# Attention pooling of a recommender tower: the second group summed in two parts, and a new order of the first two groups

## What was changed

The second group (`j == 1`) is handled in two parts: fields 0 to 14 (`FRONT` = 3 batches) with a maximum of their own, and fields 15 to 24 with the maximum over all. Between them the PSUM sums of the front are multiplied by exp(maximum of the front minus maximum over all). Each gather has a semaphore of its own. On VectorE the first group's maximum stands after field 0 of the second, and its weights after fields 1, 2, 5, 6 and 8. On ScalarE the folded copies and the scaled units stand ahead of and between the first group's absolute sums.

```diff
@@ -117,6 +117,8 @@
 BATCHES = SLOTS // GN
 EW = E + 2
 STS = 2
+
+HALVED, FRONT = 1, 3
 LK = 10
@@ -361,9 +363,9 @@
         absum = room[:, 2 * E + 12 * FP:2 * E + 14 * FP].rearrange("p (a n) -> p a n", a=2)
         padrow = room[:, 2 * E + 14 * FP:2 * E + 15 * FP]
         padded = sb("padded", [P, FP], I32)
-        nm = sb("nm", [P, 2])
-        swap = sb("swap", [P, 2])
-        nmax = sb("nmax", [P, 2])
+        extremes = sb("extremes", [P, 4, 2])
+        nm, swap, nmax, nmax_front = (extremes[:, n, :] for n in range(4))
+        shrink = side
         rden = sb("rden", [P, 2])
         q_sb = sb("q_sb", [P, E])
         qT = sb("qT", [ECH, EC, 2, P])
@@ -389,7 +391,7 @@
         s_v = sem("v_loaded")
         s_wa = sem("early_weights_loaded")
         s_top = sem("top_weights_loaded")
-        s_gat = [sem(f"gathered_{n}") for n in range(BATCHES)]
+        s_gat = [sem(f"gathered_{n}") for n in range(SLOTS)]
         s_raw = [sem(f"w7_loaded_{n}") for n in range(RAWS)]
         s_hp = [sem(f"h_plain_written_{n}") for n in range(BT)]
         s_hw = [sem(f"h_wrapped_written_{n}") for n in range(BT)]
@@ -414,6 +416,8 @@
         s_ms = sem("mask_steps")
         s_mx = sem("max_ready")
         s_pr = sem("softmax_exp_ready")
+        s_shr = sem("shrink_ready")
+        s_shrunk = sem("front_sums_shrunk")
         s_st = sem("sum_weights_ready")
         s_ws = sem("batches_summed")
         s_rd = sem("rden_ready")
@@ -462,13 +466,22 @@
                 return rflat[:, (n - 8) * size:(n - 7) * size]
             return flat1[:, 0:size]
-        def batch(j, b):
-
-            q = NB * j + b
-            return q, q % BATCHES, 16 * GN * (q // BATCHES + 1)
-
         def slot(j, n):
             return (FP * j + n) % SLOTS
+
+        def gathered(j, n):
+
+            return s_gat[slot(j, n)], 16 * ((FP * j + n) // SLOTS + 1)
+
+        def fields(j, part):
+
+            if j != HALVED:
+                return 0, FP
+            return (GN * FRONT, FP) if part else (0, GN * FRONT)
+
+        def turn(j, part):
+
+            return j + (j > HALVED or part)
         TOPS = 7
@@ -625,13 +638,13 @@
             pool.wait_ge(s_idx, 1)
             for j in range(GROUPS):
                 for n in range(FP):
-                    q, s, _ = batch(j, n // GN)
+                    q = NB * j + n // GN
                     if n % GN == 0 and q >= BATCHES:
                         pool.wait_ge(s_ws, q - BATCHES + 1)
                     pool.indirect_dma_start(stream[:, slot(j, n), 0:E], None, a[f"pair_{n}"],
                                             bass.IndirectOffsetOnAxis(idx[:, j * FP + n:j * FP + n + 1], 0))\
-                        .then_inc(s_gat[s], 16)
+                        .then_inc(s_gat[slot(j, n)], 16)
             def last_load(t):
@@ -689,9 +702,7 @@
             def score(j, n):
-                _, s, count = batch(j, n // GN)
-                if n % GN == 0:
-                    dve.wait_ge(s_gat[s], count)
+                dve.wait_ge(*gathered(j, n))
                 for a2 in range(2):
                     m = 2 * (FP * j + n) + a2
                     if m >= 2:
@@ -700,30 +711,45 @@
                     dve.scalar_tensor_tensor(junk[:, a2, :], stream[:, slot(j, n), 0:E], 1.0, wsc[:, a2, 0:E],
                                              ALU.mult, ALU.mult, accum_out=sa[:, j % 2, a2, n:n + 1]).then_inc(s_sco, 1)
-            def maximum(j):
-
-                dve.wait_ge(s_abs, FP * (j + 1))
-                dve.tensor_scalar(padded[:, :], absum[:, j % 2, :], 0.0, None, ALU.is_equal).then_inc(s_ms, 1)
-                dve.wait_ge(s_ms, 6 * j + 1)
-                dve.wait_ge(s_e1, j + 1)
+            def maximum(j, part=0):
+
+                (lo, hi), n = fields(j, part), turn(j, part)
+                dve.wait_ge(s_abs, FP * j + hi)
+                dve.tensor_scalar(padded[:, lo:hi], absum[:, j % 2, lo:hi], 0.0, None, ALU.is_equal).then_inc(s_ms, 1)
+                dve.wait_ge(s_ms, 6 * n + 1)
+                dve.wait_ge(s_e1, n + 1)
                 for s in range(2):
-                    dve.copy_predicated(es[:, j % 2, s, :], padded[:, :], padrow[:, :]).then_inc(s_ms, 1)
-                dve.wait_ge(s_ms, 6 * j + 3)
-                dve.tensor_reduce(nm[:, :], es[:, j % 2, :, :], AX.X, ALU.max).then_inc(s_ms, 1)
-                dve.wait_ge(s_ms, 6 * j + 4)
-
-                dve.tensor_scalar(swap[0:GB, :], nm[GB:P, :], -1.0, None, ALU.mult).then_inc(s_ms, 1)
-                dve.tensor_scalar(swap[GB:P, :], nm[0:GB, :], -1.0, None, ALU.mult).then_inc(s_ms, 1)
-                dve.wait_ge(s_ms, 6 * j + 6)
-                if j:
-                    dve.wait_ge(s_pr, j)
-                dve.scalar_tensor_tensor(nmax[:, :], nm[:, :], -1.0, swap[:, :], ALU.mult, ALU.min).then_inc(s_mx, 1)
+                    dve.copy_predicated(es[:, j % 2, s, lo:hi], padded[:, lo:hi], padrow[:, lo:hi]).then_inc(s_ms, 1)
+                dve.wait_ge(s_ms, 6 * n + 3)
+                dve.tensor_reduce(nm[:, :], es[:, j % 2, :, lo:hi], AX.X, ALU.max).then_inc(s_ms, 1)
+                dve.wait_ge(s_ms, 6 * n + 4)
+
+                for here, there in ((slice(0, GB), slice(GB, P)), (slice(GB, P), slice(0, GB))):
+                    if lo:
+
+                        dve.scalar_tensor_tensor(swap[here, :], nm[there, :], -1.0, nmax_front[there, :], ALU.mult,
+                                                 ALU.min).then_inc(s_ms, 1)
+                    else:
+                        dve.tensor_scalar(swap[here, :], nm[there, :], -1.0, None, ALU.mult).then_inc(s_ms, 1)
+                dve.wait_ge(s_ms, 6 * n + 6)
+                if n:
+                    dve.wait_ge(s_pr, n)
+                to = nmax_front if hi < FP else nmax
+                dve.scalar_tensor_tensor(to[:, :], nm[:, :], -1.0, swap[:, :], ALU.mult, ALU.min).then_inc(s_mx, 1)
+
+            def shrink_front():
+
+
+                dve.wait_ge(s_shr, 2)
+                dve.wait_ge(s_ws, NB * HALVED + FRONT)
+                dve.tensor_scalar(xp[:, HALVED % 2, 0:E + 1], xp[:, HALVED % 2, 0:E + 1], shrink[:, 0:1], None, ALU.mult)\
+                    .then_inc(s_shrunk, 1)
             def weights(j, b):
                 q = NB * j + b
-                if b == 0:
-                    dve.wait_ge(s_pr, j + 1)
+                if b == 0 or (j, b) == (HALVED, FRONT):
+                    dve.wait_ge(s_pr, turn(j, int(b > 0)) + 1)
                 if q >= STS:
                     dve.wait_ge(s_ws, q - STS + 1)
                 shape = [P, GN, 2, GB]
@@ -768,23 +794,26 @@
                     ins = dve.tensor_tensor(cross[0:rows, x % CR, ks[0]:ks[-1] + 1, :], others, by, ALU.mult)
                 ins.then_inc(s_cr, 1)
-            for j in range(AHEAD):
-                for b in range(NB):
-                    for n in range(GN):
-                        score(j, GN * b + n)
-                    if j and b == 0:
-                        maximum(j - 1)
-                    if j and b == 1:
-                        weights(j - 1, 0)
-                    if j and b in (2, 3):
-                        weights(j - 1, 2 * b - 3)
-                        weights(j - 1, 2 * b - 2)
-                    if j and b == 4:
-                        denominator(j - 1)
-            maximum(AHEAD - 1)
-            for b in range(NB):
-                weights(AHEAD - 1, b)
-            denominator(AHEAD - 1)
+            for n in range(FP):
+                score(0, n)
+            for n in range(FP):
+                score(1, n)
+                if n == 0:
+                    maximum(0)
+
+                if n in (1, 2, 5, 6, 8):
+                    weights(0, (1, 2, 5, 6, 8).index(n))
+                if n == GN * FRONT:
+                    maximum(1, 0)
+                if n in (16, 17, 19):
+                    weights(1, (16, 17, 19).index(n))
+                if n == 17:
+                    denominator(0)
+            maximum(1, 1)
+            shrink_front()
+            for b in range(FRONT, NB):
+                weights(1, b)
+            denominator(1)
             def take_o8(t):
@@ -836,32 +865,40 @@
         @engines.scalar
         def _(act):
-            def abs_sums(j, b):
-
-                _, s, count = batch(j, b)
-                act.wait_ge(s_gat[s], count)
-                for n in range(GN * b, GN * (b + 1)):
+            def abs_sums(j, lo, hi):
+
+                for n in range(lo, hi):
                     m = FP * j + n
+                    act.wait_ge(*gathered(j, n))
                     if m:
                         act.wait_ge(s_abs, m)
                     act.activation(ajunk, stream[:, slot(j, n), 0:E], ACT.Abs, accum_out=absum[:, j % 2, n:n + 1])\
                         .then_inc(s_abs, 1)
-            def exponentials(j):
-
-                act.wait_ge(s_sco, 2 * FP * (j + 1))
+            def exponentials(j, part=0):
+
+                lo, hi = fields(j, part)
+                act.wait_ge(s_sco, 2 * (FP * j + hi))
```

(68 more changed lines are left out.)

## The computation

```python
def _attn_pool(x, mask, w_a, b_a, w_b):
    score = jnp.exp((x @ w_a + b_a) @ w_b)
    score = jnp.where(mask == 0, PAD, score)
    p = jax.nn.softmax(score, axis=1)
    return jnp.einsum('bne,bn->be', x, p[..., 0])

mask = jnp.sign(jnp.sum(jnp.abs(x), axis=2))[..., None]
q1 = _attn_pool(x, mask, w1, b1, w2)
q2 = _attn_pool(x, mask, w3, b3, w4)
h = jnp.concatenate([q1, q2], axis=1) @ w5 + b5
f6 = h @ w6 + b6
g = (v @ v.T)[iu, ju]
cross = h[:, iu] * h[:, ju] * g          # all pairs iu < ju of 300
f7 = cross @ w7 + b7
out8 = jnp.concatenate([f6, f7], axis=1) @ w8 + b8
z = jnp.einsum('bu,bku->bk', out8, label_embedding)
# then y = relu(relu([z, dense_ctx] @ W1 + b) @ W2 + b) @ W3
```

## Where the time went without the edit

| | us |
|---|---|
| median of three runs | 1099.52 (1098.96 to 1099.80) |
| the profiled execution's own time | 1100.02 |
| span of its profile | 1097.9 |
| PE busy in the span | 930.3 (85%) |
| DVE busy | 711.9 (65%) |
| ACT busy | 593.7 (54%) |
| POOL busy | 320.4 (29%) |

### Profiler output for the unedited kernel

How to read it: one execution, slowest core, us unless ns; L and a number is a source line. 1 busy time by engine, 2 the same in 40 slices (tenths; PEclk the granted TensorE clock), 3 DMA queues, 4 the chain that set the end, 5 groups by cost and what they waited for, 6 DMA issues and landing times.

```text
span 1097.9 us, 13339 instructions
## 1 busy us (share of the span) xinstructions
PE 930.3 (85%) x3698; PEld 685.3 (62%) x3698; DVE 711.9 (65%) x2644; ACT 593.7 (54%) x1629; POOL 320.4 (29%) x352
## 2 busy tenths in 40 slices
PE   1475989999999999969999999999999989895212
PEld 1254666777677777747777777777777667663212
DVE  4861997777885333219887843397878455679874
ACT  2633596867946414353444444553543568678543
POOL 7777747547520020020000000200002001334874
PEclk9688999999999999979999999999999999998555
DMA  8646988889644358986999995988999999998993
GB/s 267 215 113 165 344 299 292 279 301 333 205 148 136 132 155 274 401 289 253 380 375 382 378 383 190 283 338 335 350 350 359 385 412 408 409 394 343 425 427 160
DMA packets 91533, 331.32 MB, mean 302 GB/s; under 512 B 12258, under 2 KB 49324, under 8 KB 81220
## 3 DMA queue, kind: packets, MB, share of 16 engines
q1 hardware_dynamic: 78404, 296.86, 72.0%
q0 software_dynamic: 12288, 33.29, 10.3%
q10 hardware_dynamic: 768, 0.34, 0.1%
HBM read 329.45 MB, written 0.95 MB: 301 GB/s over the span
## 4 chain that ended last, share of the span: by engine, by line
PE 65%; DMA 16%; DVE 8%; POOL 5%; issue 3%; ACT 3%; SPq 0%; POOLq 0%; ACTq 0%; DVEq 0%
PE acc L1115 52%; PE xp L1073 8%; DMA raw<-in_w 8%; DMA stream<-in_lab 6%; POOL stream L632 4%; DVE room L700 3%; DVE stream L815 2%; DMA second<-h_rows 1%; PE xp L1094 1%; DVE cross L756 1%; ACT raw L901 1%; ACT xp L847 1%; PE xp L1174 1%; DVE cross L759 0%; PE acc L1130 0%
## 5 line engine op out<-in xcount | busy, mean ns | idle before, releaser
L1115 PE MATMUL acc<-raw,cross 128*128 128x300 f32 (+1 forms) x2840 | 746.9, 422 | 40.8 <-DVE cross L759 19.9
L1115 PEld LDWEIGHTS acc<-raw,cross 128*128 128x128 f32 (+1 forms) x2840 | 541.3, 192 | 232.1 <-DVE cross L759 27.3
L901 ACT ACTIVATE raw<-raw,g 128x300 f32<-128x300 f32 (+1 forms) x910 | 411.3, 532 | 271.3 <-DMA raw<-in_w 267.5
L756 DVE TENSOR_TENSOR cross<-first,second 128x640 f32<-128x640 f32 (+1 forms) x276 | 222.3, 825 | 199.4 <-PE acc L1115 110.5
L632 POOL DMA_INDIRECT stream<-in_pair,idx x200 | 202.2, 1011 | 106.2 <-issue 58.5
L815 DVE CUSTOM_DVE_ANT_0 stream<-stream,xp 128x300 f32<-128x300 f32 x497 | 196.1, 459 | 9.2 <-DMA stream<-in_lab 8.9
L652 POOL DMA_DIRECT2D room<-h_rows x40 | 27.6, 1032 | 512.6 <-DVE cross L768 429.8
L700 DVE SCALAR_TENSOR_TENSOR room<-stream,wsc 128x300 f32<-128x300 f32 x400 | 165.2, 468 | 16.2 <-DMA stream<-in_pair,idx 16.2
L1073 PE MATMUL xp<-stream,early 128*128 128x301 f32 x400 | 111.7, 430 | 10.6 <-DVE early L732 10.6
L847 ACT ACTIVATE xp<-stream 128x300 f32<-128x300 f32 x200 | 84.2, 421 | 43.1 <-DMA stream<-in_pair,idx 37.1
L1073 PEld LDWEIGHTS xp<-stream,early 128*128 128x128 f32 x400 | 78.0, 196 | 39.5 <-DVE early L732 13.0
(11 more groups left out here) (85 smaller groups left out, 316.4 us busy)
## 6 DMA issues: line engine op xcount, KB each, us to landing
raw<-in_w SPq DMA_DIRECT2D x190, 750.0 KB, 6.8
stream<-in_lab SPq DMA_DIRECT2D x56, 1500.0 KB, 10.1
early<-in_lab SPq DMA_DIRECT2D x9, 1500.0 KB, 13.1
spare<-in_lab SPq DMA_DIRECT2D x9, 1500.0 KB, 10.8
second<-h_rows SPq DMA_DIRECT2D x46, 256.0 KB
raw<-in_lab SPq DMA_DIRECT2D x4, 1500.0 KB, 25.5
second<-h_rows SPq DMA_DIRECT2D x46, 128.0 KB
stream<-in_pair,idx POOLq DMA_INDIRECT x200, 4.3
```

Of the source, the lines that this page charges most:

```text
L756: ins = dve.tensor_tensor(cross[:, x % CR, 0:n, :], first[:, t, DG * s:DG * s + n, :], other.unsqueeze(1).broadcast_to([P, n, P]), ALU.mult)
L901: act.activation(tile, tile, ACT.Copy, scale=g[0:rows_of(u, k), DG * u + k:DG * u + k + 1])\
L1115: ins = pe.matmul(acc[:, t, 0:E], cross[0:rows, x % CR, k, :], raw[0:rows, v % RAWS, k * E:(k + 1) * E], start=False, stop=x == DONE[t] an ...
```

## A guess before measuring

The chain of waits before the first cross-tile product was taken as the bound: TensorE's sums end at 95.7 to 96.5 us instead of 92.3, some 3.8 late, nearly all reaching the end. Predicted 1103.3 us, range 1098 to 1107.5.

## On the chip

Change in run time: +0.62%.

| | before | after |
|---|---|---|
| median (us) | 1099.24 (4 runs) | 1106.05 (4 runs) |
| runs, lowest to highest | 1098.19 to 1099.80 | 1104.88 to 1107.77 |
| the profiled execution | 1100.02 | 1104.88 |
| span of its profile | 1097.9 | 1102.8 |

The kernel became slower: the ratio is 1.0062, with a 95% interval of 1.0046 to 1.0079, which is 6.8 us (5.1 to 8.7). So the two profiles differ by 4.9 us, not by 6.8. The fourth run of the kernel before (1098.19) moved its median from 1099.52 to 1099.24.

What follows compares the result with a forecast made beforehand.

Steps and rivals of the forecast that it cites:

- Summing three fifths of the second group early: Before the first cross-tile product: 20 of 50 matmuls stay behind the last weights, 14.7 us becomes 5.9, 8.8 us off.
- ScalarE cannot begin its absolute sums before 34.4 us: Group 0's absolute sums wait for folded products; ScalarE reaches 53.1 us, VectorE stands at the first maximum until 53.6.
- From there VectorE owes 28 us of work: After the first maximum, free at about 55: 24 fields 19.9, weights 6.7, extra maximum 1.7, waits 2 us; ends 85.3.
- The shrinking and the last weights cost 3.3 us: Scores' end to weights' start, 2.4 us before, is 3.3 with shrinking; weights 0.8, sums 5.9 to 6.7 follow.
- Nearly all of that delay reaches the end: From the first cross tile on, nearly all of some 3.8 us reaches the end; gathers may give back some tenths.
- The semaphores, booked at zero: A semaphore for each gather could start last scores up to 3 us earlier, but VectorE waits for none: gives nothing.
- The strongest way to the other side: Fold earlier or VectorE backlog smaller: scores end near 74 to 76, shorter sums win about 7 us, time 1093.

## Looking back

### Why the prediction was right, and the sizes it had wrong

The main cause of the measured 6.8 us: ScalarE's new order puts the copies of the folded weights first, and these wait for TensorE's products until 33.9 us, so the first group's absolute sums end at 54.0 us instead of 42.9, and VectorE, which now meets the first maximum after one field of the second group, stands there for 11.2 us. Putting ScalarE's first steps back alone brought the time from 1106.05 to 1097.83 us. Where the maximum moved and VectorE's order stayed, all followed nearly one for one: 8.6 us earlier in that run, with 8.6 at the last sum and 8.2 in the time; 11.5 us earlier in a run that also put the scaling of `w7` behind the maximum, with 11.4 and 11.6.

- *Summing three fifths of the second group early takes 8.8 us off the last sums.* 50 matmuls in 14.66 us became 20 in 5.34, 9.3 us less. With ScalarE's steps ordered so that the maximum comes early (near 43 us), a kernel with the split took 1094.41 us and one without it 1101.52. So the split is a gain of 7.1 us that the late start hid; 4.6 us of it are seen at the last sum (85.33 against 89.88).
- *ScalarE cannot begin its absolute sums before 34.4 us and frees the maximum at 53.6.* The folded products ended at 33.9, and the maximum, begun at 54.1, got the exponentials it needs at 54.5. Each absolute sum came 0.64 us after the one before, not 0.55: there is a wait for each gather now, and with one wait for five gathers it had been 0.58, also where ScalarE's new order was put into the kernel before.
- *From there VectorE owes 28 us of work and about 2 us of waits for sums, and ends its scores at 85.3.* It was 87.6. The waits are a term that was sized too small: they were 5.0 us (1.54, 1.10 and 2.33). The start was 0.9 us later too, and the work itself took 1.6 us less than reckoned. The largest wait came from TensorE at half clock: it had been idle for 4.38 us, and the first ten matmuls of the second group then took about 5.4 us, where ten at full clock took 2.7. The windows of the kernel after the change show the granted clock (behind the stretch and its length stand the busy times of PE, PEld, DVE, ACT and POOL, then PEclk, 1.00 being 2.4 GHz):

```profile
77.35:82.80 5.45, 5.45 (x11) 3.79 (x12) 3.12 (x15) 2.61 (x10) 4.23 (x5) 0.50 0.35 98
82.80:88.50 5.70, 5.70 (x23) 3.90 (x22) 5.22 (x24) 1.97 (x7) 4.48 (x5) 0.95 0.48 126
91.30:96.80 5.50, 5.34 (x20) 3.71 (x20) 0.80 (x3) 0.00 (x0) 4.37 (x4) 1.00 0.40 112
```

  The Trainium skill, "TensorE: Matmul & The Clock Gate", Part 1, says that the clock is gated between 1.2 and 2.4 GHz by how busy the engine has been; the trace agrees, with 0.50 behind the idle stretch and 1.00 at the end.
- *The shrinking and the last weights cost 3.3 us before TensorE starts, and the last sum ends at 95.7 to 96.5.* They cost 2.9 (87.60 to 90.50), and the end was 96.7, so the stage came out 4.4 us late, where 3.8 had been forecast. The forecast's terms (85.3, 3.3, 0.8 and 5.9 to 6.7) add up to 95.3 to 96.1, 0.4 less than it wrote; that is 3.0 to 3.8 us late.
- *Nearly all of that delay reaches the end, less some tenths; and a semaphore for each gather gives nothing.* Between the two profiles the kernel after the change is 4.4 us late at the last sum, 3.5 us at VectorE's last cross tile (994.64 against 991.19) and 4.9 us at the end (1102.8 against 1097.9). So the stretch of cross tiles gave back about 1 us, a little more than the forecast's tenths (by what, is not shown), and the closing stage behind it, in which VectorE works off label rows, took 1.5 us more. About 1 us of that is one more late landing: the changed kernel has two long waits for label rows there (1.88 and 1.78 us), the kernel before one (2.06).
- *The semaphores, booked at zero.* With a semaphore for each gather as the only change the kernel before became 1.6 us slower (1100.36 against 1098.21 us in the medians, ratio 1.0015, interval 1.0001 to 1.0028), although its last sum ended 1.2 us earlier. Its profile, too, has the second long wait for label rows (2.16 and 2.15 us), and so have all six profiles with such semaphores and none of the two without. So the step was sized too small by 0.1 to 3.1 us. How the semaphores would bring the second wait about is open.
- The rest, from 4.9 us between the profiles to 6.8 between the medians, is the spread of the executions: the profiled one was 0.8 us above its kernel's median before the change and 1.2 below it after. The folded products ended between 33.9 and 36.7 us in eight profiles, earliest in the one taken after the change. As the maximum now hangs on them, a typical run of the changed kernel should be about 1.4 us later than its profile (mean 35.3). That is worked out, not tested; the median is 1.2 us above the profiled execution.
- *The strongest way to the other side: scores end near 74 to 76 and the time is 1093.* It did not happen in the changed kernel, as its maximum was late. It did with the fold behind 15 absolute sums and the scaling behind the maximum: scores end at 76.3, 1094.41 us.

The new order on ScalarE by itself is cheap: in the kernel before it cost 1.4 us (interval 0 to 3). VectorE there had five fields scored before the maximum and idle time in front of later gathers, which cut the delay from 7.4 us at the first maximum to 4.2 at the second. Another 1.7 us came from TensorE's clock and had nothing to do with that idle time: the last 50 sums took 12.96 us at a granted clock of 1.00, against 14.64 at 0.88. In the changed kernel, moving the maximum behind five fields brought the last sum 2.7 us forward (94.1 against 96.8) and the time to 1103.13, 2 to 3 us back. It is the pair, late sums and an early place for the maximum in VectorE's order, that costs.

### What to carry to other kernels

When a step is moved forward in one engine's order, look up when its inputs end in the *new* order of the other engines: an in-order engine that meets a wait early cannot do the work behind it, and idle time that used to swallow a delay may be gone. "Trainium Architecture — The Big Picture" of the Trainium skill, section "Inside one NeuronCore", says that each engine runs its own instruction stream and meets the others only through semaphores; the 11.15 us of VectorE at its maximum, with 24 fields' scores behind it, is what that looks like. And a good change can hide behind a bad one that came with it: the split was worth 7 us once its inputs came early, and the whole measured 7 us slower.

### What the runs showed of the hardware that was not expected

- A separate wait for each gather stretched ScalarE's chain of activation and accumulator read from 0.58 to 0.64 us for each field, although the waits were long satisfied.
- The landing of the small early weights varies: the 18 folded matmuls, which wait for it, started between 24.7 and 26.9 us in eight profiles. They took 6.5 to 7.8 us, all at a granted clock of 1.00; why is open.
- In the closing stage most waits of VectorE for label rows were 0.6 to 1.3 us, but one or two in each profile were 1.8 to 2.2 us, and where there were two they lay 37 us apart. Six profiles with a semaphore for each gather have two, two profiles with one for five gathers have one; the cause stays open.
